# A graph network's last pass without arithmetic on GpSimd, and half of a scaling in the statistics pass moved to ScalarE

## The diff under test

In `p6` GpSimd has no work left. Its multiplication by gamma and its addition of beta are done by VectorE, one batch step earlier than the sum was before, and VectorE does one output scaling of eight (`LOW = 1`), ScalarE seven; the pipeline is one step shorter (`LAG = 2`). The scaling of the sums by the reciprocal degree is left out of `p6`: a table of reciprocals `RT` is written at the start, in `w5` GpSimd gathers from it the value of each edge's target (two more indirect transfers per batch), and VectorE multiplies it into the type masks that scale the messages. In `p4` GpSimd scales four columns of a batch (`VP`) and ScalarE six.

```diff
@@ -63,2 +63,4 @@
         CT = dram("degree_roots", (NP, 2))
+
+        RT = dram("degree_reciprocals", (NP, 2))
         A1, A2, A3 = (dram(f"edge_sums_{n}", (NP + TRASH, D)) for n in ("1a", "1b", "2"))
@@ -165,2 +167,4 @@
         ctn = sb("degree_roots_by_node", [P, NB * G * 2])
+        rtn = carve(AF - NB * G * 2, NB * G * 2)[0]
+        rslot = sb("degree_reciprocal_of_target", [P, T * 2])
         cslot = sb("degree_roots_of_source", [P, T * 2])
@@ -298,7 +302,8 @@
         p4 = node_pass("x_T xT_in proj z za v vs vs_T vs_in v_T vT_in stats", zs=3)
-        w5 = node_pass("hT leaky h_back ua chain3 var sd rs fin x_out")
-        p6 = node_pass("x_T xT_in gz proj sq ssq y gam xb ua stats sums squares var sd scale fin o_low o_out", xs=0)
+        w5 = node_pass("mask hT leaky h_back ua chain3 var sd rs fin x_out")
+        p6 = node_pass("x_T xT_in proj sq ssq y gam xb ua stats sums squares var sd scale fin o_low o_out", xs=0)
         state_in, slot_in, state_stored = sems("state_in", UE), sems("slot_rows_in", UE), sems("state_stored", UE)
-        LOW = 5
-        LAG = 3
+        LOW = 1
+        VP = 4
+        LAG = 2
         bn_chain = sem("bn_chain")
@@ -308,3 +313,3 @@
         KEYS = dict(e0=0, flags=1, w2=2, w3=3, w4=4, w5=5)
-        GATHERS = dict(x=0, c=1, e0=2, w2=3, w3=4, w4=5, p4=6)
+        GATHERS = dict(x=0, c=1, e0=2, w2=3, w3=4, w4=5, p4=6, w5=7)
         SCATTERS = dict(e0=0, w2=1, w3=2, w4=3, w5=4)
@@ -380,2 +385,5 @@
                          ctn[:, :].rearrange("p (b e) -> p b e", b=NB)).then_inc(roots_out, 16)
+            sp.wait_ge(roots_by_node, 4)
+            sp.dma_start(RT[0:NB * B, :].rearrange("(b p g) i -> p b (g i)", p=P, g=G),
+                         rtn[:, :].rearrange("p (b e) -> p b e", b=NB)).then_inc(roots_out, 16)
             load_steps(lambda b, s: load_x(b, s, xin, x_full, p0["x_T"], True, xin_in))
@@ -539,3 +547,3 @@
                 rows_in("c", CT[:, :], eidx[:, SRC, :], lambda k: cslot[:, (t * K + k) * 2:(t * K + k + 1) * 2], t, s)
-            pool.wait_ge(roots_out, 16)
+            pool.wait_ge(roots_out, 2 * 16)
             each(NG, 0, source_roots)
@@ -581,3 +589,3 @@
                     wait(pool, p4["za"], b + 1)
-                    nc.gpsimd.tensor_tensor(g3(ab[:, q, 0:ED]), g3(ab[:, q, 0:ED]), per_node(cD, b),
+                    nc.gpsimd.tensor_tensor(g3(ab[:, q, 0:VP * D]), g3(ab[:, q, 0:VP * D]), per_node(cD, b, VP),
                                             ALU.mult).then_inc(p4["v"].sem, 1)
@@ -587,2 +595,5 @@
             def w5_body(t, s, live):
+                if live(t):
+                    wait(pool, w5["mask"], t - UE + 1)
+                    rows_in("w5", RT[:, :], eidx[:, DST, :], lambda k: rslot[:, (t * K + k) * 2:(t * K + k + 1) * 2], t, s)
                 b = t - DEPTH["w5"]
@@ -593,20 +604,2 @@
 
-            def p6_body(t, s, live):
-                if live(t - 1):
-                    b, q = t - 1, (s - 1) % U
-                    pool.wait_ge(zin_in[q], nth(3, b, q))
-                    nc.gpsimd.tensor_tensor(g3(zin6[:, q, :]), g3(zin6[:, q, :]), per_node(rd3, b),
-                                            ALU.mult).then_inc(p6["gz"].sem, 1)
-                if live(t - 5):
-                    b, q = t - 5, (s - 5) % UL
-                    wait(pool, p6["y"], b + 1)
-                    nc.gpsimd.tensor_tensor(g3(y6[:, q, :]), g3(y6[:, q, :]), per_feature(g4B),
-                                            ALU.mult).then_inc(p6["gam"].sem, 1)
-                if live(t - 4):
-                    b, q = t - 4, (s - 4) % UL
-                    wait(pool, p6["x_T"], b + 1)
-                    nc.gpsimd.tensor_tensor(g3(xin6[:, q, :]), g3(xin6[:, q, :]), per_feature(e4B),
-                                            ALU.add).then_inc(p6["xb"].sem, 1)
-            each(NB, 5, p6_body)
-
         @block.scalar
@@ -795,3 +788,3 @@
                     wait(act, p4["za"], b + 1)
-                    for c in range(G, C):
+                    for c in range(VP, C):
                         last = nc.scalar.activation(ab[:, q, c * D:(c + 1) * D], ab[:, q, c * D:(c + 1) * D], ACT.Copy,
@@ -814,2 +807,3 @@
                     act.wait_ge(rel_ps, b + 1)
+                    wait(act, w5["mask"], b + 1)
                     wait(act, grouped, SCATTERS["w5"] * NG + b - M + 1)
@@ -876,4 +870,4 @@
                     last.then_inc(p6["y"].sem, 1)
-                if live(t - 8):
-                    b, q, o = t - 8, s % UL, s % U
+                if live(t - 7):
+                    b, q, o = t - 7, (s - 7) % UL, (s - 7) % U
                     r = (s - 5) % U
@@ -886,4 +880,4 @@
                     last.then_inc(p6["o_out"].sem, 1)
-                if live(t - 9):
-                    b, o = t - 9, (s - 9) % U
+                if live(t - 8):
+                    b, o = t - 8, (s - 8) % U
                     wait(act, p6["o_out"], b + 1)
@@ -894,3 +888,3 @@
                         act.dma_start(out_full[b], xo6[:, o, :]).then_inc(x_stored[o], 16)
-            steps(act, NB, 9, p6_body, UL)
+            steps(act, NB, 8, p6_body, UL)
 
@@ -975,3 +969,3 @@
             link(last)
-            nc.vector.reciprocal(rd3[:, :], dg3[:, :])
+            link(nc.vector.reciprocal(rd3[:, :], dg3[:, :]))
             dve.wait_ge(scalar_at, ROOTS)
@@ -983,2 +977,5 @@
                 nc.vector.tensor_copy(by_node[:, :, :, i], nodes(a)).then_inc(roots_by_node, 1)
+            by_node = rtn.rearrange("p (b g i) -> p b g i", g=G, i=2)
+            for i in range(2):
+                nc.vector.tensor_copy(by_node[:, :, :, i], nodes(rd3)).then_inc(roots_by_node, 1)
 
@@ -1245,3 +1242,12 @@
                                                    op1=ALU.max).then_inc(w5["leaky"].sem, 1)
+                if live(t - 8):
+
+                    d, p = t - 8, (s - 8) % UE
+                    dve.wait_ge(gathered[p], group(GATHERS["w5"], d, p))
+                    part = rslot[:, :].rearrange("p (e i) -> p e i", i=2)[:, d * K:(d + 1) * K, 0]
+                    masks = typm[:, :, d * K:(d + 1) * K]
+                    nc.vector.tensor_tensor(masks, masks, part.unsqueeze(1).to_broadcast([P, R, K]),
+                                            ALU.mult).then_inc(w5["mask"].sem, 1)
                 if live(t - 9):
+                    wait(dve, w5["mask"], t - 9 + 1)
                     other_type(1)
@@ -1288,3 +1294,3 @@
                 i, r = t - 4, (s - 4) % U
-                b, m = t - 6, (s - 6) % UL
+                b, m = t - 5, (s - 5) % UL
                 q = (s - 3) % U
@@ -1293,3 +1299,3 @@
                 def low_nodes(part):
-                    c, m, o, r = t - 8, s % UL, s % U, (s - 5) % U
+                    c, m, o, r = t - 7, (s - 7) % UL, (s - 7) % U, (s - 5) % U
                     wait(dve, p6["fin"], c + 1)
@@ -1308,5 +1314,8 @@
                 if live(b):
-                    wait(dve, p6["gam"], b + 1)
-                    wait(dve, p6["xb"], b + 1)
-                    nc.vector.tensor_tensor(y6[:, m, :], y6[:, m, :], xin6[:, m, :], ALU.add).then_inc(p6["ua"].sem, 1)
+                    wait(dve, p6["y"], b + 1)
+                    nc.vector.tensor_tensor(g3(y6[:, m, :]), g3(y6[:, m, :]), per_feature(g4B),
+                                            ALU.mult).then_inc(p6["gam"].sem, 1)
+                    wait(dve, p6["x_T"], b + 1)
+                    nc.vector.tensor_tensor(g3(xin6[:, m, :]), g3(xin6[:, m, :]), per_feature(e4B),
+                                            ALU.add).then_inc(p6["xb"].sem, 1)
                 if live(i - LAG):
@@ -1322,2 +1331,8 @@
                 if live(b):
+                    wait(dve, p6["gam"], b + 1)
+                    wait(dve, p6["xb"], b + 1)
+                    nc.vector.tensor_tensor(y6[:, m, :], y6[:, m, :], xin6[:, m, :], ALU.add).then_inc(p6["ua"].sem, 1)
+                if live(t - 7):
+                    low_nodes(range(LOW)).then_inc(p6["o_low"].sem, 1)
+                if live(b):
                     wait(dve, p6["ua"], b + 1)
@@ -1326,5 +1341,2 @@
                     last.then_inc(p6["stats"].sem, 1)
-                if live(t - 8):
-                    low_nodes(range(0, LOW - 1))
-                if live(b):
                     wait(dve, p6["stats"], b + 1)
@@ -1333,5 +1345,2 @@
                     nc.vector.tensor_tensor(var, six[:, :, 2], six[:, :, 5], ALU.add).then_inc(p6["sums"].sem, 1)
-                if live(t - 8):
-                    low_nodes(range(LOW - 1, LOW)).then_inc(p6["o_low"].sem, 1)
-                if live(b):
                     wait(dve, p6["sums"], b + 1)
@@ -1341,3 +1350,3 @@
                                                    op1=ALU.add).then_inc(p6["var"].sem, 1)
-            steps(dve, NB, 8, p6_body, UL)
+            steps(dve, NB, 7, p6_body, UL)
 
@@ -1556,3 +1565,3 @@
                     wait(pe, p6["xT_in"], b + 1)
-                    wait(pe, p6["gz"], b + 1)
+                    pe.wait_ge(zin_in[q], nth(3, b, q))
```

## The computation

```python
# x (100000, 128) f32; src, dst, edge_type_3 (25000,) int32; LN = layernorm over the features
x = LN(x + relu(gcn0(x)))                       # degree-normalized sums over edges and self-loops
x = LN(x + gcn(relu(gcn(x, W1, b1)), W2, b2))
h = (x * rsqrt(deg_out)) @ W                    # layer 2
agg = segment_sum(h[s], d)
h = agg * rsqrt(deg_in) + b
hn = (h - mean(h, 0)) * rsqrt(var(h, 0) + 1e-5) * gamma + beta
x = LN(x + where(hn > 0, hn, 0.01 * hn))
msg = sum_r where(edge_type == r, x[src] @ relation_weights[r], 0)    # layer 3
agg = segment_sum(msg, dst)
out = agg / maximum(deg, 1)
h = x @ lin_w.T + lin_b + out
x = LN(x + ln_gamma * (h - mu) * rsqrt(var + 1e-5) + ln_beta)
```

## Baseline

| | |
|---|---|
| time, median of 3 | 6,022.99 us |
| profiled execution | 5,968.67 us, span 5,966.9 us, mean TensorE clock 0.849 |
| busy over the span | VectorE 87%, GpSimd 69%, TensorE 65%, ScalarE 56% |
| 3,600 to 3,700 us (`p4`) | VectorE 100.00 us, GpSimd 91.00, ScalarE 58.31, clock 1.00 |
| 4,200 to 4,400 us (`w5`) | VectorE 198.23 us, GpSimd 96.23, ScalarE 167.52, clock 0.88 |
| 5,200 to 5,400 us (`p6`) | VectorE 192.05 us, TensorE 116.01, GpSimd 110.68, ScalarE 87.16, clock 0.78 |
| GpSimd in `p6` | L598 1,897 ns, L603 2,348 ns, L608 2,347 ns, one of each per batch |
| GpSimd in `p4` | L582 1,907 ns once, L510 1,467 ns twice per batch |

### Profiler output for the unedited kernel

The page is one execution under the profiler, slowest core; times in us unless marked ns, Lnnn a source line. Parts: engine busy times, 40 slices in busy tenths (PEclk is TensorE's granted clock), DMA queues, the critical chain, the costliest instruction groups (busy, mean ns, idle before and its releaser), DMA issues. The chain is left out here.

```text
span 5966.9 us, 86094 instructions
## 1 busy us (share of the span) xinstructions
PE 3906.3 (65%) x26030; PEld 3322.7 (56%) x26030; DVE 5214.2 (87%) x10972; ACT 3357.3 (56%) x8144; POOL 4142.1 (69%) x2756
## 2 busy tenths in 40 slices
PE   6699752057777777745555588866777656556554
PEld 1198740057776677745555478865555544444443
DVE  8788685099997999979988789999999879999999
ACT  0033100089998777757766555568888744444444
POOL 6677778868887688877888889954444555555554
PEclk9899975589999999976676799988888977777777
DMA  7899999899999999989999999988888644443432
GB/s 279 275 387 368 372 307 241 212 350 382 381 382 321 301 313 312 313 261 355 365 347 344 283 350 368 365 317 257 252 255 252 177 142 134 131 134 128 137 129 103
DMA packets 596556, 1652.79 MB, mean 277 GB/s; under 512 B 98067, under 2 KB 250640, under 8 KB 596108
## 3 DMA queue, kind: packets, MB, share of 16 engines
q1 hardware_dynamic: 326458, 1197.64, 55.1%
q0 software_dynamic: 185024, 141.65, 14.3%
q10 hardware_dynamic: 84626, 308.14, 13.8%
HBM read 887.30 MB, written 759.79 MB: 276 GB/s over the span
## 5 line engine op out<-in xcount | busy, mean ns | idle before, releaser
L1373 PE MATMUL ps<-ident,big 128*128 128x128 f32 x6664 | 979.2, 300 | 1071.9 <-ACT big L867 457.3
L1373 PEld LDWEIGHTS ps<-ident,big 128*128 128x128 f32 x6664 | 845.4, 156 | 1116.7 <-issue 1093.0
L525 POOL DMA_INDIRECT edge_sums<-scatter_rows,scatter_index x392 | 730.7, 1864 | 493.4 <-ACT scatter_rows L624 385.0
L1381 PE MATMUL ps<-weight,big 128*128 128x128 f32 x7840 | 996.1, 281 | 82.9 <-DVE big L1185 71.6
L1381 PEld LDWEIGHTS ps<-weight,big 128*128 128x128 f32 x7840 | 941.2, 196 | 123.5 <-issue 121.8
L1399 PE MATMUL ps<-ident,edges_key 128*128 128x128 f32 x1176 | 284.0, 330 | 615.2 <-DVE same_target L1070 517.5
L1298 DVE TENSOR_SCALAR big<-big,rs,shift 128x128 f32<-128x128 f32 x490 | 660.6, 1396 | 0.0
L603 POOL TENSOR_TENSOR big<-big,row_gam 128x1024 f32<-128x1024 f32 x98 | 230.2, 2349 | 523.5 <-ACT big L874 523.5
L1446 PE MATMUL ps<-big,same_target 128*128 128x128 f32 x2352 | 475.8, 320 | 137.2 <-ACT scatter_rows L624 134.4
L1449 PE MATMUL ps<-scatter_rows,same_target 128*128 128x128 f32 x3104 | 562.3, 312 | 0.0
L1399 PEld LDWEIGHTS ps<-ident,edges_key 128*128 128x128 f32 x1176 | 144.3, 156 | 741.4 <-DVE same_target L1070 598.4
(11 more groups left out here) (191 smaller groups left out, 11016.4 us busy)
## 6 DMA issues: line engine op xcount, KB each, us to landing
big<-state SPq DMA_DIRECT2D x294, 640.0 KB, 6.9
state<-big SPq DMA_DIRECT2D x196, 640.0 KB, 8.1
edge_sums<-zeros ACTq DMA_DIRECT2D x196, 512.0 KB
big<-edge_sums SPq DMA_DIRECT2D x196, 512.0 KB, 5.7
big<-in_x_dram SPq DMA_DIRECT2D x194, 512.0 KB, 12.1
projected_1a<-big SPq DMA_DIRECT2D x98, 640.0 KB
big<-projected_1a SPq DMA_DIRECT2D x98, 640.0 KB
projected_1b<-big SPq DMA_DIRECT2D x98, 640.0 KB
```

The lines of the kernel that those rows point to most:

```text
L525: nc.gpsimd.indirect_dma_start(out=table, out_offset=bass.IndirectOffsetOnAxis(ap=sidxt[:, i, e:e + 1], axis=0), in_=tile(t, s, k), in_off ...
L1373: last = nc.tensor.transpose(out[:, g - cols[0], :], a[:, g * D:(g + 1) * D], ident[:, :])
L1381: last = nc.tensor.matmul(out[:, g, :], a[:, g * D:(g + 1) * D], weight[:, :], start=True, stop=True)
```

## Measured

Change in run time: -6.4%.

The changed kernel took 5,633.95 us (median of 10 runs, 5,576.23 to 5,640.99) against 6,022.94 us (median of 10, 5,974.22 to 6,049.85) for the kernel before in the same comparison: a ratio of 0.9364, with a 95% interval of 0.9325 to 0.9403, or 389 us less. The profiled execution took 5,627.72 us, its span 5,625.6 us.

A forecast was written before the change was run, and what follows sets the result against it. The prediction took VectorE, 96% busy, to pace the last pass. Its terms, -410 + 40 + 10 - 15 = -375 us on a median of 6,023, gave 5,650 us, between 5,570 and 5,760.

The forecast's parts named there:

- main term: Last pass: with GpSimd out, VectorE's batch falls from 12.0 to 7.8 us; 98 batches x 4.2 us save 410 us.
- Most of the time of the small scalings is waiting for GpSimd.: Last pass, VectorE: four scalings take 6.79 us a batch during GpSimd's three operations, the fifth 0.34 us once GpSimd is done.
- The sum of VectorE's work, 7.8 us a batch.: Last pass: 12.0 - 7.0 + 0.3 + 2.3 = 7.6 us a batch, taken as 7.8 for new waits between dependent instructions.
- In the last pass ScalarE at 7.0 us a batch, TensorE within its time at a high clock.: Last pass: ScalarE, with seven output scalings instead of three, stays just below VectorE; TensorE's work fits if its clock is high.
- The relation pass, +40 us, for a mask product and two gathers a batch.: Pass with relation messages: mask product and two gathers, whose 256 small packets load the DMA engines, add about 0.4 us each batch.
- The table of reciprocals stored at the start, +10 us.: Start of the kernel: storing the new table costs 10 us.
- The statistics pass, -15 us, as the transfers were taken for its limit.: Statistics pass: GpSimd's 1.9 us halve, but with DMA engines at 0.99 the 5.4 us a batch falls little, 15 us in all.
- The strongest way to the other side: Last pass paced by TensorE at half clock, 10 us; gathers slow the relation pass from 7.7 to 10 us; about 6,070 us.

## Review

### Why the prediction was right, and which of its terms were off

It forecast 5,650 us, and 5,633.95 us were measured, 389 us less than before where it said about 375. The mechanism of the main term held; the sizes of three terms were off, and their errors partly cancel.

- **The main cause.** The last pass went from 11.77 to 7.80 us a batch, 385 us over the pass, because GpSimd's arithmetic there no longer holds up VectorE. In the middle of the pass, where a batch took 12.0 us, four of VectorE's scalings took 6.79 us beside GpSimd's work and would take about 1.1 us without it, so some 5.7 us were waiting. These went, the 1.1 us of scaling went to ScalarE, and 2.4 us of GpSimd's work came to VectorE, which leaves 7.6 of the 7.8 us measured. Three GpSimd operations per batch, of the shapes of those removed but into a spare tile that nobody reads, brought the changed kernel to 11.97 us a batch and 6,042.2 us in all, and VectorE's own waits behind them sum to the 4.2 us that the batch grew by. So it was contention (an instruction of one engine not proceeding until an independent one of the other has ended), not the chain of waits through GpSimd.
- **"Most of the time of the small scalings is waiting for GpSimd."** Right: with GpSimd idle five of them took 1.37 us, where four had taken 6.79 us. But the prediction booked the wait to the scalings, as 7.0 us that leave with them, and that reading does not carry over. With four of the five moved to ScalarE in the kernel before and GpSimd left at work, the pass still took 11.06 us a batch: sums over eight elements, 0.16 us by themselves, waited 2.2 us in their place. The subtraction was right only because the change also took GpSimd out.
- **The sum of VectorE's work, 7.8 us a batch.** Right: 7.80 us. The scaling (0.34 us) and the first of the two passes over 1,024 elements (1.16 us) had the durations read from the profile before; the second took 1.21 us instead of 1.16. The saving was put at 410 us instead of 385, as the 12.0 us a batch before came from the middle of the pass and its mean over all batches is 11.77.
- **In the last pass ScalarE at 7.0 us a batch, TensorE within its time at a high clock.** Right: ScalarE is busy 177.82 of 200 us, 6.9 us a batch, and TensorE's granted clock rose from 0.78 to 0.94, with 141.57 us busy of 200.
- **The relation pass, +40 us, for a mask product and two gathers a batch.** Too high: 746.2 us against 740.3, so +6. The mask product takes 0.16 us. The two gathers per batch (1.00 us each) filled time in which GpSimd had waited (its busy time in 200 us went from 96.23 to 132.07 us, with VectorE at 198.22), and the DMA share stayed at 0.86 against 0.85. That their 256 small packets would load the DMA engines did not show.
- **The table of reciprocals stored at the start, +10 us.** About right: the next pass started at 1,219.0 us, 14 us later than in the trace before. In the three other kernels traced that have the table it started at 1,215.4 to 1,219.6 us, and in the two without it at 1,204.6 and 1,207.3. So 8 to 15 us.
- **The statistics pass, -15 us, as the transfers were taken for its limit.** Too small a saving: 34 us were saved. With GpSimd's scaling put back to eight columns alone, the pass lasted 518.9 us instead of 485.3 and VectorE's sum of 1,280 elements took 2,878 ns instead of 1,474. A DMA share of 0.99 at 365 GB/s was not the limit: with the split the same pass moves 393 GB/s.
- **The sum.** The saving of the last pass was put 25 us too high and that of the statistics pass 19 us too low, and the cost of the relation pass 34 us too high. Together with the table the terms forecast -375 us and measured -398.5 us. The median difference of 389 us lies nearer to the forecast because another share of the runs before had the shorter of two lengths, about 54 us apart, which no term was about; that part is luck.
- **The strongest way to the other side**, 6,070 us: TensorE falls to the half clock and paces the last pass at 10 us a batch, and the new gathers hold up GpSimd's scatters, so that the relation pass takes 10 us a batch. Neither came: the granted clock of the last pass rose from 0.78 to 0.94, the scatters' mean went from 1,933 to 1,602 ns, and the relation pass took 7.7 us a batch. Its own terms add up to about 6,050 us and not 6,070.

By the Trainium skill, page "SBUF — State Buffer", section "Who interferes with whom", VectorE contends with GpSimd when an instruction has two inputs in SBUF and GpSimd's reads SBUF, or when it runs in a 2-port mode; a reduction or another one-input instruction outside those modes does not. The traces agree for the differences over eight elements (0.17 to 2.21 us) and the sum of 1,280 elements (1.47 to 2.88 us), which have two inputs, and for the statistics, eight in 1.64 us beside a running GpSimd instruction. The scaling waits too (0.34 to 1.98 us), which fits the second case; that it ran in such a mode no trace shows, and none has a reduction beside GpSimd's arithmetic.

Open: why the untouched pass `w3` took 647 us in the trace before and 701 in the trace after was not tried.

### What to carry to other kernels

In these traces a GpSimd operation on tensors cost VectorE up to its own length, wherever VectorE's next contending instruction came, even one over eight elements. So take the time in which GpSimd computes as time in which VectorE gets on only with work that doesn't contend (here the statistics), and don't expect to escape by moving the instructions that show the long durations. Where VectorE sets the pace, compare GpSimd's 6.6 us a batch with the same work on VectorE (here 2.4 us for two of the three operations) or upstream, where the rows are few (here two gathers and 0.16 us on a mask for the third). When a transfer rate looks like a ceiling, look for a faster stretch or check what else is always busy there: 0.99 of the DMA engines at 365 GB/s still left room for 8% more.

### What had not been expected of the hardware

- The wait is the same for the smallest instruction: a sum over eight elements took 2,322 ns instead of 158 and ended within 0.05 us of the end of GpSimd's instruction.
- It goes both ways, and the one that started first kept its duration. Where VectorE's addition over 1,024 elements had started 0.35 us before GpSimd's multiplication, it kept its 1.22 us and GpSimd's took 2.62 us instead of 1.90. In the statistics pass with GpSimd scaling eight columns, GpSimd's gather issued while VectorE's sum runs takes 2.06 us, and the next one 0.95 us; its 2.06 us fit 1.2 us of waiting for the sum to end and then its own time (lines of GpSimd and of the sum):

```profile
3749.07 1.90 POOL L590 TENSOR_TENSOR big<-big,rsqrt_deg 128x1024 f32<-128x1024 f32 x1
3749.45 2.88 DVE L1197 TENSOR_TENSOR big<-big 128x1280 f32<-128x1280 f32 x1
3751.13 2.06 POOL L518 DMA_INDIRECT big<-edge_sums,edges_index  x1 [0.16 <-issue]
...
3753.49 0.95 POOL L518 DMA_INDIRECT big<-edge_sums,edges_index  x1 [0.30 <-issue]
```

With the split GpSimd scales for 1.04 us, in time in which VectorE has one input in PSUM, TensorE's result memory, and only one in SBUF, the on-chip memory that both engines read, and both of its gathers take 0.98 us on average.
